# An attention kernel's start: key projection signalled by halves, low parts on GpSimd, placed apart, and one step fewer between two transpositions

### What is the reference?

```python
x = x + 0.5 * ffn(layernorm(x))            # 8 experts, top 2, gelu
x = x + attn(layernorm(x))                 # 16 heads of 8, rotary, softmax
x = x + 0.5 * ffn(layernorm(x))            # x: (4, 1024, 128) f32

q = (x @ Wq + bq).reshape(B, S, H, Dh).transpose(0, 2, 1, 3)   # k, v alike
q = apply_rope(q, rope)
k = apply_rope(k, rope)
scores = jnp.einsum('bhqd,bhkd->bhqk', q, k) / math.sqrt(Dh)
attn = jax.nn.softmax(scores, axis=-1)
out = jnp.einsum('bhqk,bhkd->bhqd', attn, v)
return out.transpose(0, 2, 1, 3).reshape(B, S, d) @ Wo + bo
```

### What does the change do?

The sum and the low part of the other half's keys are made by GpSimd; the high part stays on VectorE and its first product waits for the first projection alone. Placing is in two units per pair of heads: `place` with the high part, `low` with the low part, the latter behind the first pass of maxima. The slots of the units are listed by hand; the second pair of heads is placed in the slot of the values, so that the other half's values come two units later. One early reduction instead of two stands ahead of the first group's query with its maxima. The second transposition reads the reciprocals directly as a broadcast, without a copy, and the filler before the last outputs is 10 matmuls instead of 13.

```diff
@@ -53,7 +53,7 @@
 BUSY = {("turn_xn",): 6, ("turn_max",): 1}
 BUSY |= {("max", 1, n): 1 if n < 4 else 2 for n in range(8)}
 BUSY_EARLY, BUSY_SCORES = 4, 4
-BUSY_DEN = 13
+BUSY_DEN = 10
 
 OWN_FIRST = 1
 UNIT = 2
@@ -231,8 +231,11 @@
 
 
 def rotate(dve, kept, m, h, made, swapped, filled, read):
-
-
+    rotate_high(dve, kept, m, h, made, swapped, filled, read)
+    rotate_low(dve, kept, m, h)
+
+
+def rotate_high(dve, kept, m, h, made, swapped, filled, read):
     a, b = kept.xn[:, :, :].rearrange("p t d -> p (t d)"), kept.raw[m][:, part(h)]
     high = kept.high[m][:, part(h)]
     for table, (out, bank, w) in enumerate(((a, made, m), (b, swapped, m + 2))):
@@ -242,10 +245,14 @@
     for sem, n in read:
         dve.wait_ge(sem, n)
     dve.tensor_tensor(high, a, b, ALU.add).then_inc(kept.high_ready[m], 1)
-    dve.wait_ge(kept.high_ready[m], h + 1)
-    dve.tensor_tensor(b, a, b, ALU.add).then_inc(kept.sum_ready[m], 1)
-    dve.wait_ge(kept.sum_ready[m], h + 1)
-    dve.tensor_tensor(kept.low[m][:, part(h)], b, high.bitcast(F32), ALU.subtract).then_inc(kept.low_ready[m], 1)
+
+
+def rotate_low(eng, kept, m, h):
+    a, b = kept.xn[:, :, :].rearrange("p t d -> p (t d)"), kept.raw[m][:, part(h)]
+    eng.wait_ge(kept.high_ready[m], h + 1)
+    eng.tensor_tensor(b, a, b, ALU.add).then_inc(kept.sum_ready[m], 1)
+    eng.wait_ge(kept.sum_ready[m], h + 1)
+    eng.tensor_tensor(kept.low[m][:, part(h)], b, kept.high[m][:, part(h)].bitcast(F32), ALU.subtract).then_inc(kept.low_ready[m], 1)
 
 
 def keep_busy(pe, out, left, right, n):
@@ -1011,7 +1018,7 @@
     with ExitStack() as ctx:
         ph = Scope(nc, ctx, tag)
         BLOCKS = OWN // SLOT
-        DEN_STEPS = 4
+        DEN_STEPS = 3
         SLOTS = (RING + 1) // 2
         query = [kept.first_query, ph.sb("query", [P, OWN], F32R)]
         query_max = ph.sb("query_max", [P, 2, OWN], F32R)
@@ -1044,6 +1051,7 @@
         value_filled = ph.sem("value_filled")
         values_filled = ph.sem("values_filled")
         pro_filled = ph.sem("pro_filled")
+        key_made = ph.sem("key_made")
         pro_drained = [ph.sem(f"pro_drained{n}") for n in range(SLOTS)]
         own_placed, query_placed = kept.own_placed, kept.query_placed
         a_filled = ph.sem("a_filled")
@@ -1073,15 +1081,18 @@
             return j, rest // 2, rest % 2
 
         PAIRS_OF_MAX = HG * QT // 2
-        start = [("max", 0, 1), ("max", 0, 2), ("turn_xn",), ("max", 0, 3), ("project",), ("max", 0, 4), ("max", 0, 5)]
-        start += [("place", 0), ("max", 0, 6), ("max", 0, 7), ("place", 1)]
+
+
+        start_slot = {("max", 0, 1): 1, ("max", 0, 2): 3, ("turn_xn",): 0, ("max", 0, 3): 1, ("project",): 3,
+                      ("max", 0, 4): 0, ("max", 0, 5): 1, ("place", 0): 3, ("place", 1): 2, ("max", 0, 6): 0, ("max", 0, 7): 1,
+                      ("low", 0): 3, ("low", 1): 2, ("max", 1, 0): 0, ("max", 1, 1): 1, ("max", 1, 2): 3, ("max", 1, 3): 0,
+                      ("max", 1, 4): 1, ("max", 1, 5): 3, ("max", 1, 6): 0, ("max", 1, 7): 1, ("turn_max",): 3}
+        start = list(start_slot)
+        start_slot[("values",)] = 2
 
         own_values = {("max", 0, 2): (0, 1), ("max", 0, 3): (2,), ("project",): (3,)}
-        start += [("max", 1, n) for n in range(PAIRS_OF_MAX)] + [("turn_max",)]
-        readers = {"project": 2, "place": 2, "values": 2}
-
-        start_slot = {u: (1, 3, 0)[n % 3] for n, u in enumerate(start)}
-        start_slot[("values",)] = 2
+        OTHERS_AT = 2
+        readers = {"project": 2, "place": 0, "low": 2}
 
         def start_banks(u):
             return all_ps[:, 2 * start_slot[u]:2 * start_slot[u] + 2, :]
@@ -1091,9 +1102,10 @@
 
         def start_count(u):
 
+            own = int(start_slot[u] == start_slot[("values",)])
             if u == ("values",):
-                return readers["values"]
-            return sum(readers.get(v[0], 1) for v in start[:start.index(u) + 1] if start_slot[v] == start_slot[u])
+                return own + readers["low"] + 1
+            return own + sum(readers.get(v[0], 1) for v in start[:start.index(u) + 1] if start_slot[v] == start_slot[u])
 
         def start_place(u):
             return start.index(u) + 1
@@ -1129,7 +1141,7 @@
             a_uses[g][TURN_AT].append((g + 1, TURN))
         assert not coming
 
-        EARLY, EARLY_READ = 4, 2
+        EARLY, EARLY_READ = 4, 1
         a_order = [use for g in range(G) for p in range(POS) for use in a_uses[g][p]]
         early = a_order[:EARLY]
         later_uses = [[[use for use in uses if use not in early] for uses in group] for group in a_uses]
@@ -1205,6 +1217,7 @@
 
                 pool.memset(value[:, at, :, SUM_ROW:SUM_ROW + 1], 1.0).then_inc(value_filled, 1)
             pool.memset(max_cols[:, :, :], 0.0).then_inc(filled, 1)
+            rotate_low(pool, kept, KEY, 1)
 
             def fill(out):
                 pool.memset(out.bitcast(F32), 0.0).then_inc(key_zeroed, 1)
@@ -1274,11 +1287,10 @@
                 elif n == 1:
                     ins = dve.reciprocal(den_r[:, :], block_sum[:, :, SUM_ROW])
                 elif n == 2:
-                    ins = dve.tensor_copy(blocks, den_r[:, :].unsqueeze(2).to_broadcast([P, BLOCKS, SLOT]))
-                elif n == 3:
 
                     wait(dve, head_scaled, s)
-                    ins = dve.transpose(den_back[:, :], blocks.rearrange("p b c -> p (b c)"))
+                    ins = dve.transpose(den_back[:, :].rearrange("p (b c) -> p b c", c=SLOT),
+                                        den_r[:, :].unsqueeze(2).to_broadcast([P, BLOCKS, SLOT]))
                 ins.then_inc(den_step, 1)
 
             att_statistics(dve, kept, 1)
@@ -1287,8 +1299,8 @@
             start_maximum(0, 2)
             start_maximum(0, 3)
             u = ("project",)
-            rotate(dve, kept, KEY, 1, start_banks(u)[:, 0, :], start_banks(u)[:, 1, :],
-                   [(pro_filled, start_place(u))] * 2, [(start_drained(u), start_count(u) - 1), (start_drained(u), start_count(u))])
+            rotate_high(dve, kept, KEY, 1, start_banks(u)[:, 0, :], start_banks(u)[:, 1, :],
+                   [(key_made, 1), (pro_filled, start_place(u))], [(start_drained(u), start_count(u) - 1), (start_drained(u), start_count(u))])
             for n in range(4, PAIRS_OF_MAX):
                 start_maximum(0, n)
             for n in range(PAIRS_OF_MAX):
@@ -1353,7 +1365,7 @@
                 act.activation(keys[1][h], slot_rows(kept, OWN), ACT.Copy).then_inc(key_filled[1], 1)
 
             def take_keys(j):
-                u = ("place", j // 2)
+                u = ("low", j // 2)
                 act.wait_ge(pro_filled, start_place(u))
                 act.wait_ge(kept.max_rows_filled, 1)
                 act.activation(keys[0][1][:, j, :], start_banks(u)[:, j % 2, :], ACT.Identity,
@@ -1412,7 +1424,7 @@
                         ins = pe.transpose(first[:, t * P:(t + 1) * P], kept.xn[:, t, :], ident)
                 elif u[0] == "project":
                     pe.wait_ge(start_drained(("turn_xn",)), start_count(("turn_xn",)))
-                    project(pe, kept, first, KEY, 1)
+                    project(pe, kept, first, KEY, 1).then_inc(key_made, 1)
                     ins = project(pe, kept, second, KEY_SWAPPED, 1)
                 elif u[0] == "place":
                     heads = (2 * u[1], 2 * u[1] + 1)
@@ -1420,9 +1432,11 @@
                     pe.wait_ge(kept.high_ready[KEY], 2)
                     for j in heads:
                         for r in (0, 2):
-                            pe.matmul((first, second)[j % 2], spread(kept, j, r), kept.high[KEY][:, part(1)], start=r == 0, stop=False)
+                            ins = pe.matmul((first, second)[j % 2], spread(kept, j, r), kept.high[KEY][:, part(1)], start=r == 0,
+                                            stop=False)
+                elif u[0] == "low":
                     pe.wait_ge(kept.low_ready[KEY], 2)
-                    for j in heads:
+                    for j in (2 * u[1], 2 * u[1] + 1):
                         ins = pe.matmul((first, second)[j % 2], spread(kept, j, 1), kept.low[KEY][:, part(1)], start=False, stop=True)
                 elif u[0] == "max":
                     j, q = divmod(2 * u[2], QT)
@@ -1430,7 +1444,7 @@
                         if u[1] == 0:
                             pe.wait_ge(own_placed[j], 16 * PARTS)
                         else:
-                            placing = ("place", j // 2)
+                            placing = ("low", j // 2)
                             pe.wait_ge(start_drained(placing), start_count(placing) - 1 + j % 2)
                     for n, out in enumerate((first, second)):
                         ins = pe.matmul(out, query[0][:, (q + n) * P:(q + n + 1) * P], keys[0][u[1]][:, j, :], start=True, stop=True)
@@ -1446,6 +1460,7 @@
                 out = start_banks(("values",))[:, h, t * D:(t + 1) * D]
                 at = slice(n * P, (n + 1) * P)
                 if h == 1:
```

(5 more changed lines are left out.)

### What does the profiler show before the change?

How to read it: one execution, slowest core, us unless ns; L and a number is a source line. 1 busy time by engine, 2 the same in 40 slices (tenths; PEclk the granted TensorE clock), 3 DMA queues, 4 the chain that set the end, 5 groups by cost and what they waited for, 6 DMA issues and landing times. The chain is left out here.

```text
span 299.4 us, 3944 instructions; the slowest of 8 cores (298.3 to 299.4 us)
## 1 busy us (share of the span) xinstructions
PE 284.7 (95%) x1322; PEld 191.3 (64%) x1322; DVE 228.7 (76%) x427; ACT 195.1 (65%) x297; POOL 38.4 (13%) x38
## 2 busy tenths in 40 slices
PE   7888999999999998799999999999989999999995
PEld 3566888888888876476554544555434567788873
DVE  3589999777879999899899898888620363667775
ACT  1598787887786633730666676676779526988771
POOL 4010081000100002690000010001000016100000
PEclk9799999999999999999999999999999999999999
DMA  5755907132110221031110012000000000064201
GB/s 142 227 138 96 334 26 157 27 70 70 36 37 35 42 45 29 2 44 29 27 35 0 16 25 49 2 0 10 0 2 9 2 1 0 2 177 69 36 1 35
DMA packets 14373, 15.61 MB, mean 52 GB/s; under 512 B 2130, under 2 KB 8954, under 8 KB 14226
## 3 DMA queue, kind: packets, MB, share of 16 engines
q1 hardware_dynamic: 14354, 15.37, 21.3%
HBM read 12.70 MB, written 0.31 MB: 43 GB/s over the span
## 5 line engine op out<-in xcount | busy, mean ns | idle before, releaser
L780 ACT ACTIVATE ffn_h<-ffn_h_ps,kept_b_col 128x512 f32<-128x512 f32 x96 | 61.1, 689 | 28.3 <-PE ffn_h_ps L102 25.9
L631 DVE TENSOR_TENSOR ffn_h_lo<-ffn_h,ffn_h_hi 128x1024 fp32r<-128x1024 f32 x48 | 58.4, 1222 | 20.4 <-ACT ffn_h_hi L786 20.2
L1389 ACT ACTIVATE kept_region<-attn_all_ps 128x512 f32<-128x512 f32 x96 | 50.5, 606 | 30.7 <-PE attn_all_ps L1500 30.4
L102 PE MATMUL ffn_h_ps<-kept_turned,kept_w_hi 128*128 128x512 f32 x192 | 65.0, 404 | 0.9 <-ACT ffn_h L780 0.8
L1248 DVE TENSOR_REDUCE kept_neg_max_part<-attn_all_ps 128x1 f32<-128x512 f32 x96 | 60.1, 682 | 7.1 <-PE attn_all_ps L1464 7.0
L786 ACT ACTIVATE ffn_h_hi<-ffn_h 128x1024 fp32r<-128x1024 f32 x48 | 50.8, 1063 | 1.0 <-PE ffn_y_ps L102 1.0
L102 PEld LDWEIGHTS ffn_h_ps<-kept_turned,kept_w_hi 128*128 128x128 f32 x192 | 36.5, 191 | 11.4 <-ACT ffn_h L780 2.3
L102 PE MATMUL ffn_y_ps<-ffn_h_hi,kept_w_hi 128*128 128x512 f32 x96 | 38.7, 404 | 0.8 <-DVE ffn_h_lo L631 0.8
L102 PE MATMUL ffn_h_ps<-kept_turned,kept_w_lo 128*128 128x512 f32 x96 | 37.9, 406 | 0.2 <-DVE kept_w_lo L647 0.2
L102 PE MATMUL ffn_y_ps<-ffn_h_lo,kept_w_hi 128*128 128x512 f32 x96 | 37.7, 393 | 0.0
L102 PE MATMUL ffn_y_ps<-ffn_h_hi,kept_w_lo 128*128 128x512 f32 x96 | 37.6, 391 | 0.0
(11 more groups left out here) (174 smaller groups left out, 329.8 us busy)
## 6 DMA issues: line engine op xcount, KB each, us to landing
ffn_c_wide<-combine_weights SPq DMA_DIRECT2D x24, 256.0 KB, 4.3
kept_region<-in_W SPq DMA_DIRECT2D x16, 256.0 KB, 5.6
kept_rope<-in_rope SPq DMA_DIRECT2D x1, 1024.0 KB, 8.9
kept_x_all<-in_x SPq DMA_DIRECT2D x2, 256.0 KB, 4.9
kept_turned<-kept_high_k SPq DMA_DIRECT2D x24, 16.0 KB
kept_region<-in_W SPq DMA_DIRECT2D x1, 320.0 KB, 6.7
kept_first_query<-kept_high_q SPq DMA_DIRECT2D x4, 64.0 KB, 2.0
attn_query<-kept_high_q SPq DMA_DIRECT2D x4, 64.0 KB, 2.2
```

The lines of the kernel that those rows point to most:

```text
L102: ins = pe.matmul(out, lhs[a], rhs[b], start=start and n == 0, stop=stop and n == len(pairs) - 1)
L631: dve.tensor_tensor(h_lo[:, i % 2, c], h[:, i % H_RING, c], h_hi[:, i % 2, c].bitcast(F32), ALU.subtract).then_inc(lo_ready, 1)
L780: act.activation(h[:, i % H_RING, c, :], h_ps[:, c, :], ACT.Gelu_apprx_tanh, bias=kept.b_col[:, e * HC + c:e * HC + c + 1]).then_inc(gelu_ ...
L1389: act.activation(prob[:, k % 2, pair * PAIR + n, :], s_bank(g * EXPS + PAIR * p + n), ACT.Exp, scale=SCALE).then_inc(exp_done, 1)
```

### How long did it take before?

| | |
|---|---|
| time, median of 3 (lowest to highest) | 301.02 us (300.51 to 301.05) |
| the profiled execution's own time | 301.22 us |
| its span, slowest core (all cores) | 299.4 us (298.3 to 299.4) |
| granted TensorE clock, by core | 0.993 to 1.0 |
| TensorE busy | 284.7 us, 95% |
| VectorE busy | 228.7 us, 76% |
| ScalarE busy | 195.1 us, 65% |
| GpSimd busy | 38.4 us, 13% |

### What was predicted before the run?

VectorE was taken to bound the start of attention, with TensorE almost always busy behind it. Terms of 2.0 (second pass), 0.4 (reduction) and 0.5 us (copy) summed to 2.9, giving 298.1 us, range 297.0 to 299.8.

### What happened to the run time?

Change in run time: -0.93%.

The changed kernel took 298.09 us (median of 6; 297.55 to 298.35) against 300.86 us before (median of 6; 300.51 to 301.18): ratio 0.9907, 95% interval 0.9894 to 0.9919, that is 2.4 to 3.2 us faster. In the two profiled executions the spans of the cores went from 298.3-299.4 us to 294.9-296.2 us. The table cuts the trace into three stretches by starts of VectorE instructions; within each kernel the eight cores agree to 0.1 us. Of the five executions of one kernel further down, the one with both halves of the key work undone, one took 326.16 us at a lower granted clock on one die; its ratio leaves that one out, and the median of the other four is 299.15 us.

The account below looks back on a forecast made before the run.

Parts of the forecast that it names:

- The start is bound by VectorE and its gain reaches the end: Attention start, 115 to 142 us: VectorE bounds it; TensorE is almost always busy through the groups, so an earlier start carries through.
- An early signal brings the high part forward by one product, 0.67 us: Rotation of the other half's keys: signalled after the first projection, its high part comes 0.67 us earlier.
- Low parts on GpSimd come near 126.9 us, in time for a placing behind the first pass: Attention start: 1.4 us leaves VectorE; low keys come near 126.9 instead of 126.2, needed only behind the first maxima.
- The second pass starts near 129.4 us, 2.0 us earlier: Maxima over the other half's keys: start near 129.4 instead of 131.41 us, a term of 2.0 us.
- The pause said to appear behind the placements: Attention start, VectorE: the 0.65 us pause before the second pass goes, but a similar one appears behind the four placements.
- One early reduction instead of two, 0.4 us: Ahead of the query with its maxima: one reduction fewer, counted 0.4 of 0.6 us because the transposition then holds it.
- The copy between the last transpositions is worth 0.46 us, and fewer filler matmuls only keep TensorE out of the way: End of the last group: removing the 0.43 us copy with its gap gains 0.46 us; the filler's cut keeps TensorE clear.
- Copies inside the groups count for nothing: Middle groups: the same copies between transpositions are off the path, so their removal was counted as nothing.
- The way to slower, GpSimd's adds at 3.3 us each beside VectorE: Attention start: slow adds put low keys near 130.8, second pass near 133.0, total about 301.8 us; slower given 0.03.

### Why was the prediction right, and the step that failed?

The kernel went from 300.86 to 298.09 us. The main cause is that VectorE, which bounds the start of the attention, lost 1.45 us of work there (the sum and the low part of the keys, given to GpSimd) without a longer wait in its place, because the placing of the low parts, the matmuls that spread each head's rows into a tile of their own, was moved behind the first pass of maxima. With both of these undone the start was 1.45 us longer. The early signal gave 0.66 us more, the single early reduction about 0.45, and the end of the last group 0.65. The prediction was 298.1 us in the range 297.0 to 299.8; it had the mechanism of the start, and that of the end only in part.

- **The start is bound by VectorE and its gain reaches the end.** Right. The stretch from the attention's first statistics to the first query with its maxima ("the start") fell from 27.1 to 24.6 us, and the one from there to the last group's first transposition was 95.0 to 95.1 us in both.
- **An early signal brings the high part forward by one product, 0.67 us.** Right: with the rotation waiting for both projections again, the start was 0.66 us longer.
- **Low parts on GpSimd come near 126.9 us, in time for a placing behind the first pass.** Right: the two adds took 1.30 and 1.29 us and ended at 126.9. The new engine and the new place are one change in effect. With the low parts on VectorE and placed together with the high parts, all else changed, the start was 26.03 us. Placing them apart alone gave 25.92; GpSimd alone gave 26.66, and 27.5 on the four cores where the granted clock fell to 0.50, so by itself it cost 0.6 us or more; both together gave 24.58. With GpSimd making the low parts but the placing joined, the whole kernel took 300.91 us (ratio 0.9995): in the whole time nothing of the gain was left.
- **The second pass starts near 129.4 us, 2.0 us earlier.** It started at about 129.2 (126.90 plus two of the ten reductions of 1.16 us each), 2.2 us earlier, and the columns of maxima behind it came 2.1 us earlier. The pause said to appear behind the placements did, 0.47 us.
- **One early reduction instead of two, 0.4 us.** Borne out by the two traces: from the joining of the maxima to the query it took 1.74 us before (140.75 to 142.49), with two reductions in between, and 1.29 after (138.68 to 139.97), with one. No kernel was run with this alone; 2.56 us less the 0.66 and the 1.45 that were measured leave 0.45.
- **The copy between the last transpositions is worth 0.46 us, and fewer filler matmuls only keep TensorE out of the way.** This is the step that failed: it gave the whole of the term to the copy and nothing to the filler. The stretch from the last group's first transposition to the next layer's first statistics ("the tail") gained 0.65 us. Before, the thirteen filler matmuls and not the division held the outputs. With thirteen of them and no copy the tail was 4.58 us, as before; with ten and the copy 4.40; with ten and no copy 3.93. So the copy's removal alone gives nothing, the filler's cut alone 0.18, and both 0.65; the copy is worth its 0.46 only on top of the filler's cut. The rows of the trace before show it: the filler runs from 237.40 to 240.65, the first scaled tile is ready near 240.13 (239.85 plus 0.28), the outputs begin at 240.49 as the filler ends (starts and ends of matmuls overlap), and VectorE waits 0.24 us for them.
- **Copies inside the groups count for nothing.** Right: with them back, the stretch that holds the groups was 95.0 to 95.2 us.
- **The way to slower, GpSimd's adds at 3.3 us each beside VectorE.** It did not come; no add of this shape took over 1.32 us in the attention of any run. While the two adds ran, VectorE reduced from PSUM. The Trainium skill (GPSIMD Engine Reference, "Specifications") names contention for the SBUF interfaces with VectorE instructions of two SBUF inputs or in a two-port mode. No VectorE instruction with two SBUF inputs ran beside these adds; the reductions have one input, and it lies in PSUM. The trace does not contradict the page: 1.30 and 1.29 us is what an add of this shape took before, also beside reductions (1.29). What they would take beside such instructions no run here shows.

The rows behind the steps on the reduction and on the copy, from the trace of the kernel before:

```profile
140.75 0.17 DVE L1256 TENSOR_TENSOR attn_neg_max<-kept_neg_max_part 128x16 f32<-128x16 f32 x1 [0.20 <-DVE kept_neg_max_part L1238]
141.29 1.29 DVE L1248 TENSOR_REDUCE kept_neg_max_part<-attn_all_ps 128x1 f32<-128x512 f32 x2
...
237.40 3.25 PE L254 MATMUL attn_all_ps<-kept_w_hi 128*128 128x512 f32 x13
239.85 0.88 DVE L1337 TENSOR_TENSOR attn_head_sum<-attn_all_ps,attn_den_back 128x128 f32<-128x128 f32 x4
240.49 1.06 PE L1525 MATMUL attn_all_ps<-kept_wo,attn_head_sum 128*128 128x128 f32 x8
240.98 0.89 DVE L1341 TENSOR_TENSOR kept_x_all<-kept_x_all,attn_all_ps 128x128 f32<-128x128 f32 x4 [0.24 <-PE attn_all_ps L1525]
```

In total the stretches gained 3.2 us where the sum said 2.9. The sum was taken from 301.02 us, and the kernel before came out at 300.86. The medians differ by 2.8 us with an interval of 2.4 to 3.2, so the nearness of 298.09 to 298.1 is partly chance.

### What carries over to other kernels?

When work is moved from the bounding engine to a slower one, look for where the engine that feeds the bounding one waits for the result. Here that was TensorE: only with its use of the low parts behind work that does not need them did the move gain 1.45 us; with the use left in place the start was 0.6 us longer than without the move, on the cores at full clock. When filler matmuls bridge a wait, what follows starts when both the filler and the awaited work have ended. Shortening the awaited work gave nothing here until the filler was cut too, and the sign was a small idle time (0.24 us) of VectorE that the engine with the filler ended. For parts worth some tenths of a per cent, cut the trace at fixed instructions and compare the stretches on all cores: those that were changed agreed to 0.05 us in each kernel, but for the cores where the clock fell, while the medians of the whole time moved by a few tenths.

### What did the runs show of the hardware?

- One and the same wait of 1.45 us on TensorE, behind 1.17 us of matmuls and a wait of 0.47 us, was followed by a granted clock of 0.50 for about three microseconds on four of the eight cores of one execution, and by 1.00 throughout on the four others. The start was 0.85 us longer where it fell (27.5 against 26.66). In the kernel before, where the longest wait in this stretch (122 to 132 us) is 1.14 us, and in the changed one, where it is 0.48 us, the clock stayed at 1.00 there on all eight cores.
- A 32x32-block transposition of 128x512 f32 took 0.71 us from a full tile and 0.71 us from a 128x16 tile broadcast over 32 columns, so the copy that spread it first (0.43 us) saved no time in the transposition.
- The two 128x512 f32 adds took 1.26 to 1.31 us each on GpSimd, over all cores of every run that had them there, against 0.69 us on VectorE.
